# Cross-attention and FFN: three maxima matmuls of a batch change places around the burst of values

## The chip, the cores and the metric

One core of a Trainium2 chip runs the whole kernel. The metric is the device time of one execution in microseconds, the median of several runs.

## The reference

A layer of cross-attention over a long context, followed by a feed-forward layer with one expert. 32 batches, 56 queries and 1500 keys each, width 128, 16 heads of 8.

```
x = x + attention(key=ctx, value=ctx, query=layernorm(x))      # ctx: (32, 1500, 128), x: (32, 56, 128)
    k, v, q = ctx @ Wk + bk, ctx @ Wv + bv, query @ Wq + bq    # split into 16 heads of 8
    attn = softmax(q k^T / sqrt(8)) over the 1500 keys
    out  = (attn v) @ Wo + bo
x = x + relu(layernorm(x) @ W1[1] + b1[1]) @ W2[1] + b2[1]     # the gate always picks expert 1
```

## The kernel before

Every engine has a program of its own, written out by hand; semaphores order them. The work runs in steps, one for each batch b. A step scores batch b (24 score units: 12 tiles of 125 keys, two halves of the heads), and beside it prepares the batches behind: the maxima of batch b+1, which give the shift inside its exponentials, and the transposes and K and V projections of b+1 and b+2. The end of batch b-1 is also finished in it.

A step has four quarters (`slot` 0 to 3 in the code, `SLOTS`), each with six score units n = 0 to 5 (L486). Ahead of unit 2 stands the burst of values: three tiles of probabilities times values (L501, 48 matmuls in the trace), which sum into one bank. Quarters 1 to 3 do the tiles of batch b that the quarter before has scored, quarter 0 the last three tiles of batch b-1. Ahead of unit 4 ("early") and at a quarter's end ("late") stand the projections: transposes (L424) in quarter 0, K projections (L439, L440, L442) in quarters 1 and 2, V projections (L451) in quarters 2 and 3. In quarter 3 the sums of the batch before are turned (L510) ahead of the burst, and at the end its inverse is spread (L518) and the shift of the next batch is turned into rows (L471).

The 24 maxima matmuls of a batch (L463, 500 keys for one pair of heads each) are strewn between these. `MX_PLACES` names the places in a quarter in the order in which PE comes to them: 1 (ahead of unit 1), "sums" and "attend" (both ahead of the burst; the turned sums stand between them), 2 and 3 (ahead of units 2 and 3, so 2 is directly behind the burst), "early" (ahead of the early projections), 4, 5 (ahead of units 4 and 5) and "late" (behind the late projections). `MX_COUNTS` has one row for each quarter: how many maxima stand at each place. The maxima go through three PSUM banks in turn (`X_BANK`), so one waits until VectorE has reduced the third before it.

VectorE (DVE) takes its work in a fixed order too: a reduction for each maximum (L830), the low part of K (L853, `store_k_lo`) ahead of the reductions that `K_LO_AT` names by quarter and number, the inversion of the sums (L814, L816) ahead of a reduction of quarter 3 whose number is counted from `MX_COUNTS`, and, when all 24 are reduced, the split of the shift into three bf16 parts: six small instructions in a chain (L836 to L848). PE's shift rows (L471) wait for the last of these. Then DVE and ScalarE copy the rows (L874, L700) into q_pack, for which the next batch's first scores wait. ScalarE takes the exponentials (L654), and stores the projections (L663, L669, L677). GpSimd splits the context into two parts, copies q_pack (L330) behind the last scores, and issues the q_mx transfers; SP issues the context loads and the k_pack transfers.

Of the kernel before, what the change touches and what calls it, by code (L numbers as in the profile page):

```python
# [42 lines left out]
def xattn_ffn_kernel(nc, x, ctx, Wk, bk, Wv, bv, Wq, bq, Wo, bo, W1, b1, W2, b2, out):  # L43
# [38 lines left out]


    MX_PLACES = (1, "sums", "attend", 2, 3, "early", 4, 5, "late")
    MX_COUNTS = ((0, 0, 0, 1, 1, 1, 1, 1, 1), (1, 0, 1, 1, 1, 0, 1, 1, 1), (1, 0, 1, 1, 1, 1, 1, 1, 0),
                 (1, 1, 1, 1, 0, 0, 0, 0, 0))
    MX_FIRST = [sum(sum(c) for c in MX_COUNTS[:s]) for s in range(SLOTS + 1)]
    assert MX_FIRST[-1] == MX
    K_LO_AT = {(1, 5): 0, (2, 0): 1, (2, 5): 2}
# [3 lines left out]
    with ExitStack() as es:  # L93
# [106 lines left out]
        def inside(b, d=0):  # L200

            return not isinstance(b.n, int) or 0 <= b.n + d < B
# [164 lines left out]
        def _(pe):  # L367
# [87 lines left out]
            def score_max(b1_, n):  # L455
                c, p = n // PAIRS, n % PAIRS
                if c == 0 and p % 2 == 0:
                    pe.wait_ge(q_packed[p // 2], 16 * PACKS * (b1_.n + 1))
                if c in (0, 2) and p % 2 == 0:
                    pe.wait_ge(k_packed[c // 2][p // 2], 16 * PACKS * (b1_.n + 1))  # L460
                if n >= len(X_BANK):
                    pe.wait_ge(max_reduced, MX * b1_.n + n - len(X_BANK) + 1)
                mm(ps[0:PC, X_BANK[n % len(X_BANK)], 0:UC], q_mx[:, b1_.par, p // 2, PC * (p % 2):PC * (p % 2) + PC],  # L463
                   k_pack[0:3 * R, b1_.par, p // 2, UC * c:UC * c + UC],
                   start=True, stop=True).then_inc(max_scored, 1)
# [56 lines left out]
            def step(b, in_first=lambda: None):  # L522
                bm, b1_, b2_ = b.plus(-1), b.plus(1), b.plus(2)

                def maxima(slot, place):
                    if inside(b, 1):
                        at = MX_PLACES.index(place)
                        first = MX_FIRST[slot] + sum(MX_COUNTS[slot][:at])
                        for n in range(first, first + MX_COUNTS[slot][at]):
                            score_max(b1_, n)  # L530
# [222 lines left out]
        def _(dve):  # L753
# [58 lines left out]
            def invert_sums(bm):  # L812
                dve.wait_ge(sums_turned, bm.n + 1)
                vec.reciprocal(inv_sum[:].rearrange("p i j -> p (i j)"), ps[0:PC, B_BANK, 0:PAIRS]).then_inc(sums_inverted, 1)  # L814
                dve.wait_ge(sums_inverted, 2 * bm.n + 1)
                vec.tensor_tensor(inv_mask[:], inv_sum[:].rearrange("p i (j o) -> p i j o", o=1).broadcast_to([PC, 2, G, R]),  # L816
                                  block_mask[:].rearrange("p i (o r) -> p i o r", o=1).broadcast_to([PC, 2, G, R]),
                                  ALU.mult).then_inc(sums_inverted, 1)
# [37 lines left out]
            def step(b, in_first=lambda: None):  # L856
                bm, b1_, b2_ = b.plus(-1), b.plus(1), b.plus(2)
                for slot in range(SLOTS):
                    if slot == 0 and inside(b, -1):
                        store_acc(bm)  # L860
                    for n in range(MX_FIRST[slot], MX_FIRST[slot + 1]):
                        at = slot, n - MX_FIRST[slot]
                        if at in K_LO_AT and inside(b, 2):
                            store_k_lo(b2_, K_LO_AT[at])
                            if K_LO_AT[at] == 1:
                                in_first()
                        if at == (LAST, sum(MX_COUNTS[LAST][:3])) and inside(b, -1):
                            invert_sums(bm)
# [80 lines left out]
```

## Time and profile before

| | us |
|---|---|
| median of 3 runs | 850.24 (849.73 to 850.47) |
| the profiled execution | 850.19 |
| its span, first to last instruction | 848.2 |
| PE busy | 817.0 (96%) |
| DVE busy | 682.9 (81%) |
| ScalarE busy | 552.5 (65%) |
| GpSimd busy | 436.7 (51%) |
| one batch in the middle | 24.25 or 24.35 |

Busy times are unions of the recorded spans; a matmul's recorded end is modelled, and the records of neighbours overlap. The chain of waits gives each matmul only the time by which it carries the row on, so it is the better measure of what a matmul costs.

### The profile page before, as it was taken

The numbers are of one execution on the slowest core, as the hardware profiler recorded it, in microseconds if no ns is written. First come the engines' busy times: TensorE is split into PE (matmuls) and PEld (weight loads), VectorE is DVE, ScalarE is ACT, GpSimd is POOL, SyncE is SP. The second block draws the span as 40 slices with busy tenths as digits, with TensorE's granted clock in tenths as the row PEclk, the third lists the DMA queues.
The fourth block names the chain that finished last, engine by engine and source line by source line (L and its number), as shares of the span: only waits on it lengthen the run. The fifth ranks groups of instructions, "written<-read, shape, count | busy, mean of one in ns | idle before, by whom it ended". The sixth has DMA issues, their size and how long they took to land.

```text
span 848.2 us, 30679 instructions
## 1 busy us (share of the span) xinstructions
PE 817.0 (96%) x10541; PEld 700.7 (83%) x10541; DVE 682.9 (81%) x1354; ACT 552.5 (65%) x1116; POOL 436.7 (51%) x694
## 2 busy tenths in 40 slices
PE   3689999999999999999999999999999999999988
PEld 2368888888888888888888888888888888888875
DVE  4777888888888888888888888888888888888855
ACT  2437666767666667666666767676667676766663
POOL 6755555654446566544465655445656644555000
PEclk9979999999999999999999999999999999999999
DMA  4665555455555654555555445655554455555101
GB/s 141 157 152 128 154 139 143 133 143 139 142 150 131 159 132 129 144 139 143 148 148 141 132 122 135 156 147 147 146 139 131 128 146 140 148 131 125 32 3 44
DMA packets 58720, 112.12 MB, mean 132 GB/s; under 512 B 19490, under 2 KB 42404, under 8 KB 58692
## 3 DMA queue, kind: packets, MB, share of 16 engines
q1 hardware_dynamic: 46404, 100.72, 46.1%
q0 software_dynamic: 12288, 11.03, 5.2%
q8 instruction: 17, 0.28, 0.2%
q14 instruction: 11, 0.09, 0.0%
HBM read 26.02 MB, written 0.92 MB: 32 GB/s over the span
## 4 chain that ended last, share of the span: by engine, by line
PE 93%; DVE 2%; DMA 1%; POOL 1%; ACT 1%; issue 1%; SPq 0%; POOLq 0%
PE ps L463 24%; PE ps L486 20%; PE ps L501 19%; PE ps L451 11%; PE ps L424 5%; PE ps L442 3%; PE ps L439 2%; PE ps L440 2%; PE ps L471 2%; PE ps L518 2%; DMA ctx_rows<-in_ctx_dram 1%; PE ps L510 1%; PE ps L599 1%; PE ps L607 1%; DVE mx L830 1%; POOL q_mx L354 1%
## 5 line engine op out<-in xcount | busy, mean ns | idle before, releaser
L830 DVE TENSOR_REDUCE mx<-ps 112x1 f32<-112x500 f32 x768 | 475.0, 671 | 44.6 <-PE ps L463 39.1
L654 ACT ACTIVATE probs<-ps 125x448 f32<-125x448 f32 x768 | 379.2, 551 | 194.5 <-PE ps L486 193.4
L463 PE MATMUL ps<-k_pack,q_mx 96*112 96x500 f32 x768 | 321.8, 421 | 2.3 <-DVE mx L830 1.1
L486 PEld LDWEIGHTS ps<-q_pack,k_pack 128*125 128x125 f32 x1536 | 262.6, 188 | 31.7 <-ACT probs L654 5.9
L486 PE MATMUL ps<-q_pack,k_pack 128*125 128x224 f32 x1536 | 286.5, 279 | 1.7 <-ACT probs L654 1.7
L354 POOL DMA_DIRECT2D q_mx<-q_diag x384 | 189.8, 502 | 6.9 <-issue 6.2
L501 PE MATMUL ps<-probs,v_ext 125*32 125x112 f32 (+1 forms) x6144 | 173.7, 261 | 0.0
L463 PEld LDWEIGHTS ps<-k_pack,q_mx 96*112 96x112 f32 x768 | 135.8, 177 | 36.7 <-DVE mx L830 17.2
L501 PEld LDWEIGHTS ps<-probs,v_ext 125*32 125x32 f32 (+1 forms) x6144 | 141.3, 104 | 26.3 <-issue 22.0
L330 POOL CAST q_pack<-q_mx 96x896 fp32r<-96x896 f32 x32 | 29.7, 927 | 201.4 <-PE ps L486 196.6
L318 POOL TENSOR_TENSOR c_lo<-ctx_t,c_hi 128x500 fp32r<-128x500 f32 x93 | 117.8, 1267 | 17.4 <-POOL c_hi L315 17.4
L315 POOL CAST c_hi<-ctx_t 128x500 fp32r<-128x500 f32 x93 | 56.2, 604 | 112.7 <-ACT ctx_t L669 101.8
L451 PE MATMUL ps<-wv_sb,ctx_t 128*125 128x128 f32 x768 | 104.8, 280 | 0.0
L451 PEld LDWEIGHTS ps<-wv_sb,ctx_t 128*125 128x125 f32 x768 | 93.2, 191 | 3.1 <-issue 0.2
L677 ACT ACTIVATE k_hi<-ps,bk_sb 128x500 fp32r<-128x500 f32 x96 | 65.5, 682 | 27.8 <-PE ps L442 26.8
L853 DVE SCALAR_TENSOR_TENSOR k_lo<-ps,bk_sb,k_hi 128x500 fp32r<-128x500 f32 x96 | 70.5, 735 | 14.2 <-ACT k_hi L677 12.4
L663 ACT COPY v_ext<-ps 125x512 f32<-125x512 f32 x96 | 56.3, 587 | 29.2 <-PE ps L451 27.6
L669 ACT COPY ctx_t<-ps 128x500 f32<-128x500 f32 x96 | 53.2, 588 | 16.4 <-PE ps L424 12.8
L424 PE MATMUL ps<-ident,ctx_rows 125*128 125x125 f32 x384 | 52.8, 274 | 7.6 <-DMA ctx_rows<-in_ctx_dram 7.6
L424 PEld LDWEIGHTS ps<-ident,ctx_rows 125*128 125x128 f32 x384 | 44.6, 143 | 10.7 <-issue 8.2
L810 DVE COPY acc_sb<-ps 128x224 f32<-128x224 f32 x32 | 12.5, 392 | 41.8 <-PE ps L501 41.8
L442 PE MATMUL ps<-c_lo,wk_hi 128*128 128x500 f32 x93 | 36.5, 393 | 1.1 <-POOL c_lo L318 1.1
(91 smaller groups left out, 513.8 us busy)
## 6 DMA issues: line engine op xcount, KB each, us to landing
k_pack<-k_hi SPq DMA_DIRECT2D x256, 125.0 KB, 2.4
ctx_rows<-in_ctx_dram SPq DMA_DIRECT2D x32, 750.0 KB
k_pack<-k_lo SPq DMA_DIRECT2D x128, 125.0 KB, 2.4
k_pack<-k_hi SPq DMA_DIRECT2D x256, 62.5 KB, 2.0
q_mx<-q_diag POOLq DMA_DIRECT2D x384, 28.0 KB, 2.1
k_pack<-k_lo SPq DMA_DIRECT2D x128, 62.5 KB, 2.0
x_sb<-in_x_dram SPq DMA_DIRECT2D x1, 896.0 KB, 5.4
out_dram<-probs SPq DMA_DIRECT2D x3, 256.0 KB, 2.3
```

The costliest lines, as they stand in the source:

```text
L318: nc.gpsimd.tensor_tensor(c_lo[:, cols], ctx_t[:, b2_.par, cols], c_hi[:, cols].bitcast(F32), ALU.subtract).then_inc(c_lo_made, 1)
L354: pool.dma_start(q_mx[R * term:R * term + R, b2_.par, g].bitcast(F32), q_diag[R * g:R * g + R, part].rearrange("p i q -> p (i q)").bitcast ...
L424: last = nc.tensor.transpose(ps[:, bank, KP * s:KP * s + KP], ctx_rows[:, b2_.par, UT * u + s], ident[0:KP, 0:KP])
L442: mm(ps[:, K_UNIT[u], 0:UC], wk_hi[:], c_lo[:, cols], start=False, stop=True).then_inc(k_projected, 1)
L451: last = mm(ps[0:KP, V_UNIT[u], D * s:D * s + D], ctx_t[:, b1_.par, KP * t:KP * t + KP], wv_sb[:], start=True, stop=True)
L463: mm(ps[0:PC, X_BANK[n % len(X_BANK)], 0:UC], q_mx[:, b1_.par, p // 2, PC * (p % 2):PC * (p % 2) + PC], k_pack[0:3 * R, b1_.par, p // 2, U ...
L486: last = mm(ps[0:KP, S_BANK[half], GC * g:GC * g + GC], k_pack[:, b.par, 2 * half + g, KP * t:KP * t + KP], q_pack[:, b.par, 2 * half + g] ...
L501: last = mm(ps[R * j:R * j + hi - lo, O_BANK, PC * i:PC * i + PC], v_ext[:, b.par, t, j, lo:hi], probs[0:KP, 2 * (t % RING) + j // 2, GC * ...
L654: nc.scalar.activation(probs[0:KP, 2 * (t % RING) + half], ps[0:KP, S_BANK[half], 0:HALF], ACT.Exp, scale=SCALE).then_inc(exped, 1)
L677: nc.scalar.activation(k_hi[:, UC * u:UC * u + UC], ps[:, K_UNIT[u], 0:UC], ACT.Identity, bias=bk_sb[:]).then_inc(k_hi_stored, 1)
L830: vec.tensor_reduce(mx[:, n % PAIRS, n // PAIRS:n // PAIRS + 1], ps[0:PC, X_BANK[n % len(X_BANK)], 0:UC], AX.X, ALU.max).then_inc(max_redu ...
L853: vec.scalar_tensor_tensor(k_lo[:, cols], ps[:, K_UNIT[u], 0:UC], bk_sb[:], k_hi[:, cols].bitcast(F32), ALU.add, ALU.subtract).then_inc(k_ ...
```

## The change

Three numbers of the table move, one in each of quarters 1 to 3. In all three the maximum at "attend", directly ahead of the burst of values, is taken away. Quarter 1 gets one at "early" for it, quarter 2 one at "late", quarter 3 one at place 3. The sum of each quarter stays, so no maximum changes its quarter, its bank or its number, and DVE's order changes only where it follows the numbers inside a quarter.

```diff
     MX_PLACES = (1, "sums", "attend", 2, 3, "early", 4, 5, "late")
-    MX_COUNTS = ((0, 0, 0, 1, 1, 1, 1, 1, 1), (1, 0, 1, 1, 1, 0, 1, 1, 1), (1, 0, 1, 1, 1, 1, 1, 1, 0),
-                 (1, 1, 1, 1, 0, 0, 0, 0, 0))
+    MX_COUNTS = ((0, 0, 0, 1, 1, 1, 1, 1, 1), (1, 0, 0, 1, 1, 1, 1, 1, 1), (1, 0, 0, 1, 1, 1, 1, 1, 1),
+                 (1, 1, 0, 1, 1, 0, 0, 0, 0))
```

PE around the burst of quarter 2, before (L463 a maximum, L486 a pair of score matmuls, L501 the burst):

```order
L486 MATMUL ps<-q_pack,k_pack 125x224 x2
L463 MATMUL ps<-k_pack,q_mx 112x500
L486 MATMUL ps<-q_pack,k_pack 125x224 x2
L463 MATMUL ps<-k_pack,q_mx 112x500
L501 MATMUL ps<-probs,v_ext 32x112 x4
L501 MATMUL ps<-probs,v_ext 17x112 x4
L501 MATMUL ps<-probs,v_ext 32x112 x4
L501 MATMUL ps<-probs,v_ext 17x112 x4
L501 MATMUL ps<-probs,v_ext 32x112 x4
L501 MATMUL ps<-probs,v_ext 17x112 x4
L463 MATMUL ps<-k_pack,q_mx 112x500
```

The burst stands directly behind a maximum. The same place after the change:

```order
L486 MATMUL ps<-q_pack,k_pack 125x224 x2
L463 MATMUL ps<-k_pack,q_mx 112x500
L486 MATMUL ps<-q_pack,k_pack 125x224 x2
L501 MATMUL ps<-probs,v_ext 32x112 x4
L501 MATMUL ps<-probs,v_ext 17x112 x4
L501 MATMUL ps<-probs,v_ext 32x112 x4
L501 MATMUL ps<-probs,v_ext 17x112 x4
L501 MATMUL ps<-probs,v_ext 32x112 x4
L501 MATMUL ps<-probs,v_ext 17x112 x4
L463 MATMUL ps<-k_pack,q_mx 112x500
```

It now stands directly behind a pair of scores, as it does in quarter 0 of both kernels. PE around the burst of quarter 3, before (L510 the turned sums, L451 a V projection):

```order
L463 MATMUL ps<-k_pack,q_mx 112x500
L510 MATMUL ps<-sum_sel,acc_sb 112x4 x2
L463 MATMUL ps<-k_pack,q_mx 112x500
L501 MATMUL ps<-probs,v_ext 32x112 x4
L501 MATMUL ps<-probs,v_ext 17x112 x4
L501 MATMUL ps<-probs,v_ext 32x112 x4
L501 MATMUL ps<-probs,v_ext 17x112 x4
L501 MATMUL ps<-probs,v_ext 32x112 x4
L501 MATMUL ps<-probs,v_ext 17x112 x4
L463 MATMUL ps<-k_pack,q_mx 112x500
L486 MATMUL ps<-q_pack,k_pack 125x224 x4
L451 MATMUL ps<-wv_sb,ctx_t 125x128 x4
```

One maximum follows the burst, the batch's last. After the change:

```order
L463 MATMUL ps<-k_pack,q_mx 112x500
L510 MATMUL ps<-sum_sel,acc_sb 112x4 x2
L501 MATMUL ps<-probs,v_ext 32x112 x4
L501 MATMUL ps<-probs,v_ext 17x112 x4
L501 MATMUL ps<-probs,v_ext 32x112 x4
L501 MATMUL ps<-probs,v_ext 17x112 x4
L501 MATMUL ps<-probs,v_ext 32x112 x4
L501 MATMUL ps<-probs,v_ext 17x112 x4
L463 MATMUL ps<-k_pack,q_mx 112x500
L486 MATMUL ps<-q_pack,k_pack 125x224 x2
L463 MATMUL ps<-k_pack,q_mx 112x500
L486 MATMUL ps<-q_pack,k_pack 125x224 x2
```

The burst stands directly behind the turned sums, and two maxima follow it. DVE from the third low part of K (L853) to the split of the shift (L836 its first step), as a difference:

```order
 L853 SCALAR_TENSOR_TENSOR k_lo<-ps,bk_sb,k_hi 128x500
-L830 TENSOR_REDUCE mx<-ps 112x1 x5
-L814 RECIPROCAL inv_sum<-ps 112x8
-L816 TENSOR_TENSOR inv_mask<-inv_sum,block_mask 112x256
-L830 TENSOR_REDUCE mx<-ps 112x1
+L830 TENSOR_REDUCE mx<-ps 112x1 x4
+L814 RECIPROCAL inv_sum<-ps 112x8
+L816 TENSOR_TENSOR inv_mask<-inv_sum,block_mask 112x256
+L830 TENSOR_REDUCE mx<-ps 112x1 x2
 L836 TENSOR_REDUCE neg_max<-mx 112x8
```

The inversion of the sums goes one reduction forward, and two reductions stand between it and the split. The six reductions from the third low part of K to the split are as many as before, but the two maxima that end quarter 2 (place 5 and "late") are now the first of them, since place 4 of quarter 2 is reduced ahead of the low part of K.

## Rows read from the trace of the kernel before

**Rows 1.** The page: engines' busy time, and the chain by engine.
```profile
PE 817.0 (96%) x10541; PEld 700.7 (83%) x10541; DVE 682.9 (81%) x1354; ACT 552.5 (65%) x1116; POOL 436.7 (51%) x694
...
PE 93%; DVE 2%; DMA 1%; POOL 1%; ACT 1%; issue 1%; SPq 0%; POOLq 0%
```

**Rows 2.** One-batch windows: length, PE, PEld, DVE, ACT, POOL busy, granted clock, DMA.
```profile
309.70:333.95 24.25, 24.25 (x327) 21.14 (x325) 20.31 (x40) 16.68 (x35) 13.28 (x22) 1.00 0.56 143
333.95:358.30 24.35, 24.35 (x328) 21.25 (x326) 20.22 (x40) 16.66 (x35) 13.43 (x22) 1.00 0.54 139
```

**Rows 3.** Waits, 300 to 700 us: total, times, longest (us).
```profile
PEld ps L463 <- DVE mx L830: 7.6, 42, 0.2
```

**Rows 4.** Chain of waits, an even batch: start, length (us), what.
```profile
407.09 0.47 PE ps L463
...
420.08 1.29 PE ps L501 x48
```

**Rows 5.** Chain of waits, quarters 1 to 0 of an odd batch.
```profile
425.71 0.23 PE ps L463
425.95 1.29 PE ps L501 x48
427.23 0.41 PE ps L463
...
431.45 0.37 PE ps L463
431.83 1.29 PE ps L501 x48
...
438.04 0.32 PE ps L463
438.36 1.29 PE ps L501 x48
...
441.37 0.53 PE ps L486 x4
...
443.90 0.43 PE ps L486 x4
444.33 1.29 PE ps L501 x48
```

**Rows 6.** Timeline of DVE, odd batch: start, length, instruction, [idle before <- releaser].
```profile
427.69 1.27 DVE L830 TENSOR_REDUCE mx<-ps 112x1 f32<-112x500 f32 x2 [0.73 <-PE ps L463]
...
429.96 0.74 DVE L853 SCALAR_TENSOR_TENSOR k_lo<-ps,bk_sb,k_hi 128x500 fp32r<-128x500 f32 x1
...
436.50 3.01 DVE L830 TENSOR_REDUCE mx<-ps 112x1 f32<-112x500 f32 x5
...
440.09 0.68 DVE L830 TENSOR_REDUCE mx<-ps 112x1 f32<-112x500 f32 x1
440.81 0.18 DVE L836 TENSOR_REDUCE neg_max<-mx 112x8 f32<-112x24 f32 x1
...
441.96 0.18 DVE L848 CAST shift<-rest 112x8 bf16<-112x8 f32 x1
```

**Rows 7.** Timeline of PE, the same batch.
```profile
427.16 0.48 PE L463 MATMUL ps<-k_pack,q_mx 96*112 96x500 f32 x1
...
427.70 0.39 PE L463 MATMUL ps<-k_pack,q_mx 96*112 96x500 f32 x1
...
428.61 0.39 PE L442 MATMUL ps<-c_lo,wk_hi 128*128 128x500 f32 x1
...
439.58 0.48 PE L463 MATMUL ps<-k_pack,q_mx 96*112 96x500 f32 x1
...
442.26 0.57 PE L471 MATMUL ps<-ident_bf,shift 112*32 112x112 bf16 x8
```

**Rows 8.** Timeline of the first batch, where PE waits for the split of the shift.
```profile
77.51 0.18 DVE L848 CAST shift<-rest 112x8 bf16<-112x8 f32 x1
...
77.75 0.57 PE L471 MATMUL ps<-ident_bf,shift 112*32 112x112 bf16 x8 [0.29 <-DVE shift L848]
```

## The prediction

> **What bounds the kernel now.** I read the page first, then the waits of a stretch in the middle, then two batches as windows, and last the chain and the two engines' timelines of one batch. TensorE (PE) is busy 817 of 848.2 us and holds 93% of the chain [rows 1], so the time is the length of its row of instructions, plus the few places where it waits. A whole batch takes 24.25 us or 24.35 us, in turn, with PE busy for all of it and VectorE (DVE) for about 20.2 us; the granted clock there is 1.00, the 2.4 GHz level [rows 2]. Between 300 and 700 us the weight loads of the maxima matmuls wait 7.6 us for DVE's reductions [rows 3]; in between, DVE idles 0.73 us for a matmul behind burst 1 [rows 6]. So DVE is idle after the bursts and late before them, and PE pays a little for that.
>
> Where it pays is seen in the chain. A maximum costs PE 0.23 us at its usual place, also directly ahead of the burst of quarter 1. Ahead of the burst of quarter 2 it costs 0.47 us in the even batch [rows 4] and 0.37 us in the odd one, and ahead of the burst of quarter 3, behind the sums (L510), 0.32 us [rows 5]. The even and odd batches differ in this one piece: 0.10 us each.
>
> **The change part by part.** Nothing is added or taken away: 24 maxima, 24 reductions and 4 bursts a batch stay. Three maxima go behind the burst. I price each interval from burst to burst.
>
> *Quarter 0 to 1.* The maximum ahead of burst 1 leaves. What is then ahead of that burst is a pair of scores, as it is today at burst 0: there the four scores take 0.43 us and the burst its 1.29 us, and behind a maximum the burst takes 1.29 us as well [rows 5]. Entering the burst from a score costs nothing more. **-0.23 us.**
>
> *Quarter 1 to 2.* The maximum from quarter 1 comes in ahead of the K projection, +0.23 us; the one ahead of burst 2 goes, with its wait: -0.47 us or -0.37 us, mean -0.42 us. Is there a new wait? Count from the start of the first maximum behind burst 1 (427.16 us). PE starts maxima at 0, 0.54 (427.70), then 0.98, 1.90, 2.34, 3.47 and 3.91 us. DVE starts a reduction 0.52 us after a maximum that it waited for (427.69 against 427.16 us), reductions in a row stand 0.585 us apart, and k_lo follows its K projection by 1.35 us (428.61 to 429.96 us) [rows 6, 7]. So the reductions start at 0.52, 1.11, 1.69 and 2.33 us, k_lo at 3.0 us (L442 is now 0.23 us later), reductions at 3.7 and 4.25 us, the second k_lo at 4.84 us and the last reduction at 5.5 us. Each maximum needs the bank of the third before it. The tightest is the third maximum of quarter 2, which starts at 5.74 + 0.98 = 6.72 us and needs a reduction that ends at 6.15 us. No wait. **-0.19 us.**
>
> *Quarter 2 to 3.* The maximum comes in behind the V projection, +0.23 us, and the one between the sums and burst 3 goes, -0.32 us. On DVE, a reduction now stands ahead of the third k_lo, where DVE idles today, so k_lo moves by some 0.1 us; its readers (the sums, and the k_pack transfers, which SP issues behind the last scores) come over 1 us later. The same walk has the bank of the last maximum ahead of the sums free 0.3 us early. What no row shows is the burst directly behind the sums. The two ends: it begins when the chain lets the sums end (438.04 us), so that all 0.32 us is saved, or it begins no sooner than it does today behind the maximum (438.36 us), so that nothing is [rows 5]. I take the first, as the burst starts on the end of what stands ahead of it, behind scores and behind a maximum. **-0.09 us**, up to +0.23 us.
>
> *Quarter 3 to the next 0.* Here the change costs. Today one maximum follows burst 3, and it is the last of its batch. Its reduction starts 0.51 us after it (440.09 against 439.58 us), the first of the six small steps that split the shift starts 0.72 us later, and the last of them ends at 442.14 us, 1.33 us on; PE starts the shift rows (L471) at 442.26 us [rows 6, 7]. That is 0.12 us after DVE is done. Where PE did wait for this split, in the first batch, it started 0.06 us after it (77.69 to 77.75 us) [rows 8]. So PE arrives 0.06 us behind DVE today and is not held up. With the change two maxima follow the burst. Both are there early (0 and 0.54 us), but their reductions are one after the other: the second starts at 0.51 + 0.59 = 1.10 us, the split ends at 1.10 + 0.72 + 1.33 = 3.15 us, and PE may start the shift rows at 3.21 us. Today it does at 442.26 - 439.58 = 2.68 us. PE itself, with one maximum more and without the 0.10 us that the later scores (0.53 us for four, against 0.43) [rows 5] now lose to ScalarE, would be there at 2.68 + 0.23 - 0.10 = 2.81 us. **+0.53 us**: 0.13 us of work and 0.40 us of waiting. The inversion of the sums, which the diff moves one reduction forward on DVE, falls into the burst and frees DVE before 0.51 us. Behind the wait stand on PE the V projection and the next batch's scores, in order, so nothing fills it and nothing after it gets it back. The shift copies keep their distance to it; GpSimd's copy of q_pack waits for the last scores, which come earlier than the shift; its q_mx transfers wait for maxima of a step before.
>
> Here a rule speaks against the change. Reductions in a row stand (3.01 - 0.68) / 4 = 0.58 us apart, though one is recorded with 0.68 us [rows 6]. The Trainium skill, "VectorE: DVE Perf Modes", section "The DRAIN you can't avoid", says that the next operation starts only when the pipe is empty. With 0.68 us for the step the last term would be +0.62 us; with the row's 0.585 us it is +0.53 us, and the row is taken.
>
> **The sum.** -0.23 - 0.19 - 0.09 + 0.53 = +0.02 us a batch. Thirty batches have it whole (1 to 29, and 0 and 30 about half each): +0.6 us. At the head no bursts run, and the last batches without projections wait for DVE today; I put both at 0, ±0.5 us. The profiled execution took 850.19 us, 2.0 us more than its span, and the median is 850.24 us, so they agree. 848.2 + 0.6 + 2.0 = **850.8 us**. 0.2% is 1.7 us, or 0.06 us a batch, and is about what a measurement of this kernel can tell from no change.
>
> **The rivals.**
> 1. *The wait goes and no other comes.* If the split still met PE in time, the last term would be +0.13 us, the sum -0.38 us a batch, 848.2 - 11.4 + 2.0 = 838.8 us. For it: DVE idles around the bursts [rows 6]. Against it: DVE cannot start the last reduction before the one ahead of it, and there are 0.06 us to spare. It needs 0.34 us from somewhere. 0.05.
> 2. *Each gain is a little larger or the wait a little smaller*, by over 0.08 us a batch in all: 846 to 848 us. 0.12.
> 3. *Slower: the burst behind the sums is entered late.* Leaving a burst costs 0.18 us (a maximum behind it takes 0.41 us, others 0.23) [rows 5]. If the entry from the short sums matmuls costs as much, 30 x 0.18 = 5.4 us: 856.2 us; from 0.04 us on it decides the sign. For it: the maximum there, 500 columns long, may cover something now. Against it: no entry in the rows shows a cost. The Trainium skill, "TensorEngine Tiling (Array Packing)", section "Key Properties", says that changing the tiling mode drains the engine, which would hold for entering as for leaving. 0.15.
> 4. *Slower: the two reductions stand 0.68 us apart*, as the DRAIN rule has it: 30 x 0.09 = 2.7 us more, 853.5 us. 0.08.
> 5. *Slower: DVE's backlog.* It now idles ahead of each burst's end with less behind it, and takes six reductions and two k_lo between bursts 1 and 2. If k_lo holds up the row by over 0.3 us more than I walked, the maxima ahead of the sums wait, 0.1 to 0.25 us a batch: 854 to 858 us. 0.12.
>
> **How the numbers follow.** The forecast, a draw within 1.7 us of 850.2, has 0.48. Faster: rivals 1 and 2, 0.17. Slower: rivals 3 to 5, 0.35. The range takes in rivals 2 to 5 but not 1, nor the upper end of 3: 846.5 to 857 us. The likeliest case's own range is 849 to 852 us.
>
> **What would show it.** In the chain after: no maximum ahead of a burst above 0.25 us, and from burst to burst, beginning with quarter 0 to 1, 5.64, 5.74, 6.44 and 6.50 us (the sum is 24.32 us, and even and odd batches get equal), where today's rows give 5.87, 5.88, 6.53 and 5.97 us [rows 4, 5]. In the waits a line of L471 for DVE's L848 with about 0.4 us a batch must appear, and that of L463 for DVE must go. Rival 1 is right if the first of these lines is missing; rival 3 if the burst behind the sums starts over 0.04 us later than the sums end; rival 4 if the two reductions behind burst 3 start 0.68 us apart; rival 5 if the maxima ahead of the sums still wait. The forecast is wrong where the four intervals together leave 24.25 to 24.37 us.

## The result: 2.6% slower, and the profile after

The changed kernel takes 871.07 us (median of 4 runs, 870.55 to 875.74) against 850.09 us before (4 runs, 849.73 to 850.47). The ratio is 1.026, with an interval from 1.0237 to 1.0282. The forecast was a draw, 850.8 us, with a range up to 857 us. It was wrong: the time lies 14 us above the range.

The page after, with the same instructions as before (busy time by engine; the chain by engine; the chain by line):

```profile
span 868.6 us, 30679 instructions
...
PE 810.5 (93%) x10541; PEld 706.6 (81%) x10541; DVE 698.6 (80%) x1354; ACT 553.5 (64%) x1116; POOL 436.7 (50%) x694
...
PE 82%; DVE 11%; issue 3%; POOL 1%; DMA 1%; ACT 1%; SPq 0%; DVEq 0%; POOLq 0%
PE ps L463 22%; PE ps L501 19%; PE ps L486 16%; PE ps L451 7%; PE ps L424 5%; DVE mx L830 4%; DVE shift L848 3%; PE ps L442 2%; PE ps L439 2%; PE ps L440 2%; PE ps L471 2%; DMA ctx_rows<-in_ctx_dram 1%; PE ps L510 1%; PE ps L599 1%; DVE shift L840 1%
```

PE is busy 6.5 us less than before, and the span is 20.4 us longer. DVE has gone from 2% to 11% of the chain [rows 1], and its busy time has risen by 15.7 us although it runs the same 1354 instructions. So some of DVE's instructions got longer. The list by line names two steps of the split that it did not have before: L848, the last cast, a tile of 112 x 8 numbers, holds 3% of the time, and L840, the first cast, 1%.

Two batches as windows (length, then busy time of PE, PEld, DVE, ACT, POOL, granted clock, DMA):

```profile
398.90:424.60 25.70, 24.08 (x329) 21.34 (x328) 21.49 (x39) 16.90 (x35) 15.09 (x24) 1.00 0.55 140
424.60:448.90 24.30, 23.98 (x329) 21.30 (x327) 20.28 (x39) 16.58 (x34) 11.63 (x20) 1.00 0.51 133
```

The odd batch takes 24.30 us, between the 24.25 and 24.35 us of [rows 2] and close to the forecast (24.32 us). The even one takes 1.4 us more, at the same granted clock of 1.00, the 2.4 GHz level. Both have new PE waits, since PE is busy for 24.0 to 24.1 us of each. The waits say for what (300 to 700 us: total, times, longest):

```profile
PEld ps L471 <- DVE shift L848: 18.3, 16, 1.8
...
PE ps L471 <- DVE shift L848: 15.5, 16, 1.6
```

The wait of L463 for DVE's reductions [rows 3] is gone from this stretch. The wait of L471 for the split, which was forecast at 0.4 us a batch, comes to 15.5 us in 16 batches, with one of up to 1.6 us.

The timeline at the end of an even batch, with DVE, GpSimd (POOL) and PE together:

```profile
422.44 0.18 DVE L844 CAST shift<-rest 112x8 bf16<-112x8 f32 x1
422.66 0.17 DVE L846 TENSOR_TENSOR rest<-rest,shift 112x8 f32<-112x8 f32 x1
422.86 0.93 POOL L330 CAST q_pack<-q_mx 96x896 fp32r<-96x896 f32 x1 [6.20 <-PE ps L486]
422.87 1.48 DVE L848 CAST shift<-rest 112x8 bf16<-112x8 f32 x1
...
423.75 0.55 POOL L335 TENSOR_TENSOR q_diag<-q_hi,head_mask 128x224 fp32r<-128x224 f32 x1
...
424.27 0.55 POOL L335 TENSOR_TENSOR q_diag<-q_lo,head_mask 128x224 fp32r<-128x224 f32 x1
...
424.40 0.37 PE L471 MATMUL ps<-ident_bf,shift 112*32 112x112 bf16 x4 [1.62 <-DVE shift L848]
```

and at the end of the odd batch behind it:

```profile
448.26 0.17 DVE L846 TENSOR_TENSOR rest<-rest,shift 112x8 f32<-112x8 f32 x1
...
448.46 0.18 DVE L848 CAST shift<-rest 112x8 bf16<-112x8 f32 x1
...
448.70 0.57 PE L471 MATMUL ps<-ident_bf,shift 112*32 112x112 bf16 x8 [0.32 <-DVE shift L848]
448.85 0.93 POOL L330 CAST q_pack<-q_mx 96x896 fp32r<-96x896 f32 x1 [6.60 <-PE ps L486]
```

In the odd batch the cast takes 0.18 us, is done before GpSimd's copy of q_pack (L330) starts, and PE waits 0.32 us. In the even batch the copy starts at 422.86 us, 7 ns before the cast by the records. The same cast then takes 1.48 us: it ends at 424.35 us, 0.05 us after GpSimd's first product (L335) ended at 424.30. PE waits 1.62 us. This holds in 14 of the 32 batches, each time with a cast of 1.47 to 1.49 us and a copy that starts 6 to 22 ns before it. The group over the whole run (busy us, mean ns) shows it too:

```profile
L848 DVE CAST shift<-rest 112x8 bf16<-112x8 f32 x32 | 24.0, 751 | 1.1
```

A mean of 751 ns, where the other 18 batches have 185, is the sign to look for: one group of equal instructions with two durations.

Where the burst of values starts tells what became of each interval (the chain, from burst 3 of the even batch to burst 3 of the odd one):

```profile
418.37 0.30 PE ps L510 x4
418.67 1.29 PE ps L501 x48
419.96 0.43 PE ps L463
...
422.87 1.49 DVE shift L848
424.40 0.57 PE ps L471 x8
...
426.47 1.29 PE ps L501 x48
...
432.12 1.29 PE ps L501 x48
...
437.83 1.29 PE ps L501 x48
...
443.98 0.30 PE ps L510 x4
444.28 1.29 PE ps L501 x48
```

From quarter 0 to 1, 1 to 2 and 2 to 3 it is 5.65, 5.71 and 6.45 us here; the medians over all batches are 5.65, 5.73 and 6.45 us. From quarter 3 to the next 0 (the turn, below) it is 6.49 us in the odd batches and 7.80 us (418.67 to 426.47) in the even ones: 1.3 us more, which is what the cast grew by (1.48 less 0.185).

The 20.4 us of the two spans divide like this. The 31 intervals of quarter 0 to 1 and the 32 each of 1 to 2 and 2 to 3 give back 4.8, 5.6 and 3.0 us, the first burst comes 4.7 us earlier (56.9 against 61.7 us), and the end is 0.4 us shorter. The early start is not shown to come from the change: before, the granted clock was 0.83, 0.59 and 0.84 from 40 to 50, 50 to 56 and 56 to 62 us, and after it was 1.00 in all three; the kernel before with one wait added (below) has its first burst at 59.3 us. Quarter 3 to 0 costs 38.86 us: some 31 x 0.52 = 16.1 us are the forecast term of work and wait, 14 x 1.3 = 18.2 us the blocked cast, and some 4.5 us remain. They lie in four of the 14 long turns, which take 8.75 to 9.08 us. Behind the wait the granted clock was lower there (windows behind the long cast at 321.4 us, columns as above):

```profile
322.90:325.00 2.10, 2.05 (x16) 1.96 (x17) 1.45 (x3) 0.53 (x1) 0.47 (x1) 0.68 0.40 97
325.00:328.00 3.00, 3.00 (x55) 2.60 (x55) 0.12 (x2) 1.47 (x3) 0.00 (x0) 0.66 0.42 104
```

0.68 and 0.66 mean that part of each window ran at the 1.2 GHz level. The interval behind such a turn is longer too (5.96 to 6.29 us, where 5.65 is usual); together the four cost some 6.4 us.

### The profile page after: what moved, and what is told of

Read it like the earlier page. It is cut to its first block, busy times and chain, and to the rows that moved or that the text cites. A ratio compares the mean times of both kernels' runs of the same rounds, so it can differ in the third digit from the quotient of the medians.

```text
span 868.6 us, 30679 instructions
## 1 busy us (share of the span) xinstructions
PE 810.5 (93%) x10541; PEld 706.6 (81%) x10541; DVE 698.6 (80%) x1354; ACT 553.5 (64%) x1116; POOL 436.7 (50%) x694
## 4 chain that ended last, share of the span: by engine, by line
PE 82%; DVE 11%; issue 3%; POOL 1%; DMA 1%; ACT 1%; SPq 0%; DVEq 0%; POOLq 0%
PE ps L463 22%; PE ps L501 19%; PE ps L486 16%; PE ps L451 7%; PE ps L424 5%; DVE mx L830 4%; DVE shift L848 3%; PE ps L442 2%; PE ps L439 2%; PE ps L440 2%; PE ps L471 2%; DMA ctx_rows<-in_ctx_dram 1%; PE ps L510 1%; PE ps L599 1%; DVE shift L840 1%
## 5 line engine op out<-in xcount | busy, mean ns | idle before, releaser
L463 PE MATMUL ps<-k_pack,q_mx 96*112 96x500 f32 x768 | 318.9, 417 | 2.7 <-DVE mx L830 1.8
L486 PEld LDWEIGHTS ps<-q_pack,k_pack 128*125 128x125 f32 x1536 | 269.1, 189 | 33.1 <-ACT probs L654 5.7
L486 PE MATMUL ps<-q_pack,k_pack 128*125 128x224 f32 x1536 | 287.3, 276 | 2.1 <-ACT probs L654 2.1
L501 PE MATMUL ps<-probs,v_ext 125*32 125x112 f32 (+1 forms) x6144 | 175.6, 263 | 0.0
L463 PEld LDWEIGHTS ps<-k_pack,q_mx 96*112 96x112 f32 x768 | 135.4, 176 | 33.8 <-issue 24.8
L501 PEld LDWEIGHTS ps<-probs,v_ext 125*32 125x32 f32 (+1 forms) x6144 | 143.1, 104 | 12.3 <-issue 1.0
L330 POOL CAST q_pack<-q_mx 96x896 fp32r<-96x896 f32 x32 | 29.7, 928 | 191.1 <-PE ps L486 185.2
L451 PE MATMUL ps<-wv_sb,ctx_t 128*125 128x128 f32 x768 | 106.0, 282 | 0.0
L451 PEld LDWEIGHTS ps<-wv_sb,ctx_t 128*125 128x125 f32 x768 | 94.0, 192 | 3.0
L853 DVE SCALAR_TENSOR_TENSOR k_lo<-ps,bk_sb,k_hi 128x500 fp32r<-128x500 f32 x96 | 70.1, 731 | 2.1 <-ACT k_hi L677 0.3
L810 DVE COPY acc_sb<-ps 128x224 f32<-128x224 f32 x32 | 12.5, 392 | 48.3 <-PE ps L501 48.3
L471 PE MATMUL ps<-ident_bf,shift 112*32 112x112 bf16 x256 | 18.1, 214 | 30.0 <-DVE shift L848 30.0
```

What stands on the lines that cost most here:

```text
L451: last = mm(ps[0:KP, V_UNIT[u], D * s:D * s + D], ctx_t[:, b1_.par, KP * t:KP * t + KP], wv_sb[:], start=True, stop=True)
L486: last = mm(ps[0:KP, S_BANK[half], GC * g:GC * g + GC], k_pack[:, b.par, 2 * half + g, KP * t:KP * t + KP], q_pack[:, b.par, 2 * half + g] ...
L501: last = mm(ps[R * j:R * j + hi - lo, O_BANK, PC * i:PC * i + PC], v_ext[:, b.par, t, j, lo:hi], probs[0:KP, 2 * (t % RING) + j // 2, GC * ...
L853: vec.scalar_tensor_tensor(k_lo[:, cols], ps[:, K_UNIT[u], 0:UC], bk_sb[:], k_hi[:, cols].bitcast(F32), ALU.add, ALU.subtract).then_inc(k_ ...
```

## The experiments

Two theories. **S**: the cast of the split and GpSimd's copy and products keep each other out; whichever starts first runs, and the other waits for its end. **T**: the cast is only slow because it now falls beside other busy work (PE, ScalarE, transfers). Each run was compared with the kernel before on the same chip (849.81 to 850.39 us).

### GpSimd's copy waits for the split

```diff
                     if inside(b, -1):
                         pool.wait_ge(scored, 2 * KT * b.n)
+                    if inside(b):
+                        pool.wait_ge(shift_split, b.n + 1)
                     pool.sem_inc(gate, 1)
```

This is the changed kernel with that one wait added. The two lines shift those behind them by 2, so L850 is the cast here.

> The changed kernel, in which GpSimd's copy of q_pack (L330) also waits until DVE has split the shift. Theory S, one at a time: the last cast of the split (L848, SBUF to SBUF) cannot run while GpSimd's copy and q_diag products run, because the change makes the split 0.5 us later and the copy does not move. Then L848 takes 0.185 us in all batches instead of 1.48 us in every second one, the turn from burst 3 to burst 0 is 6.49 us in all batches, no granted clock falls in mid-run, and the time is 868.6 - 14 x 1.30 - 6 (four drops of the clock) = about 844 us of span, 846 us. Theory T, GpSimd is not the cause: the last cast is slow because it now runs beside other work of PE, ScalarE or the DMA queues. Then every second turn stays at 7.8 us and the time at 870 us.

848.07 us, ratio 0.999 (0.9971 to 1.0008). The timeline of an even batch:

```profile
416.25 0.18 DVE L850 CAST shift<-rest 112x8 bf16<-112x8 f32 x1
...
416.49 0.52 PE L473 MATMUL ps<-ident_bf,shift 112*32 112x112 bf16 x7 [0.32 <-DVE shift L850]
416.72 0.93 POOL L332 CAST q_pack<-q_mx 96x896 fp32r<-96x896 f32 x1 [6.70 <-DVE shift L850]
```

The cast takes 185 ns in all 32 batches, the turn from quarter 3 to 0 takes 6.49 or 6.50 us in all but the first two and the last two, which are shorter, and none is longer than its neighbours. The whole loss went with the copy moved away, while PE, ScalarE and the transfers beside the cast stayed. So the copy and what follows it on GpSimd are the cause, as S has it, and T falls. This run is also the forecast without the missing piece: against before, the sums over all batches of the four intervals changed by -6.8, -5.4, -2.9 and +16.3 us, +1.2 us together, where +0.6 us was forecast.

### The change in quarters 1 and 2 alone, and in quarter 3 alone

```diff
-    MX_COUNTS = ((0, 0, 0, 1, 1, 1, 1, 1, 1), (1, 0, 1, 1, 1, 0, 1, 1, 1), (1, 0, 1, 1, 1, 1, 1, 1, 0),
-                 (1, 1, 1, 1, 0, 0, 0, 0, 0))
+    MX_COUNTS = ((0, 0, 0, 1, 1, 1, 1, 1, 1), (1, 0, 0, 1, 1, 1, 1, 1, 1), (1, 0, 0, 1, 1, 1, 1, 1, 1),
+                 (1, 1, 1, 1, 0, 0, 0, 0, 0))
```

> Quarters 1 and 2 of the change alone; quarter 3 as before. Both theories: the gains stay (-0.22 us into burst 1, -0.20 us into burst 2 as a mean), burst 3 comes 0.23 us later for the maximum at the end of quarter 2, the turn from burst 3 to burst 0 stays at 5.97 us since the split keeps its place, L848 takes 0.185 us: -0.19 us a batch, 30 x 0.19 = 5.7 us, 844.4 us; up to 5 us less if the start of the kernel gets shorter as it did in the changed one. If the moves of quarters 1 and 2 were part of the cost, it would be over 850 us.

842.35 us, ratio 0.993 (0.9906 to 0.9953). The intervals are 5.64, 5.73, 6.77 and 5.97 us: gains of 0.23 and 0.2 us, a loss of 0.23 us for the maximum that came in behind the V projection, and an untouched turn. The copy starts 0.44 or 0.84 us after the cast does, as before, and nothing is blocked.

```diff
-                 (1, 1, 1, 1, 0, 0, 0, 0, 0))
+                 (1, 1, 0, 1, 1, 0, 0, 0, 0))
```

> Quarter 3 of the change alone; quarters 1 and 2 as before. Both theories: all of the loss is here. Burst 3 comes 0.3 us earlier, the turn to burst 0 takes 6.49 us, and 7.8 us in every second batch: 30 x 0.2 + 15 x 1.3 = 26 us, and 6 us more if the granted clock falls again: 872 to 882 us. If the loss needs all three moves, it is near 856 us (30 x 0.2).

884.4 us, ratio 1.0429 (1.04 to 1.0457). The intervals are 5.88, 5.87 or 5.98, and 6.21 us, and the turn is 6.49 us in odd batches and 7.79 us or more in even ones, with a mean cast of 787 ns. So the whole loss sits in quarter 3. It is larger than expected because seven of the 14 long turns, not four, took over 8 us (8.34 to 9.01). Behind the first of them the granted clock was 0.77 and 0.60 (windows, columns as above):

```profile
177.80:180.00 2.20, 2.20 (x19) 2.11 (x20) 1.57 (x3) 0.79 (x2) 0.41 (x1) 0.77 0.45 110
180.00:183.00 3.00, 3.00 (x53) 2.52 (x53) 0.19 (x1) 1.20 (x3) 0.00 (x0) 0.60 0.38 94
```

### Making the two meet in the kernel before: inconclusive

```diff
                     if inside(b, -1):
                         pool.wait_ge(scored, 2 * KT * b.n)
+                    if inside(b):
+                        pool.wait_ge(shift_step, 5 * b.n + 3)
```

This is the kernel before with a wait of the copy for the middle of the split, which should have brought both together.

> The kernel before, all maxima at their old places, but GpSimd's copy of q_pack also waits until the third of the six steps of the split is done, so that it starts in the middle of the split in every batch. Theory S: a later step of the split (L846 or L848) takes about 1.3 us longer in all batches, PE waits for it at L471, the turn from burst 3 to burst 0 grows from 5.97 to about 7.2 us, and the time by 30 x 1.25 = 37 us, to 887 us or more if the granted clock falls. Theory T: the steps keep their 0.17 to 0.19 us and the time stays at 850 us.

850.03 us, ratio 1.0024 (1.0002 to 1.0045). They did not meet: the scores still come last, so the added wait only moved the copy from 0.44 to 0.52 us behind the cast's start. Only in the first batch did they fall together, and there the cast took 1.33 us. What it did show is that an added wait that is already satisfied costs GpSimd some 0.08 us (0.09 us in the odd batches). The next run uses that.

### A nudge of 0.07 us

```diff
                     if inside(b, -1):
                         pool.wait_ge(scored, 2 * KT * b.n)
+                    if inside(b):
+                        pool.wait_ge(shift_step, 5 * b.n + 1)
```

This is the changed kernel with a wait that is already satisfied (the first step of the split, over 0.8 us earlier), put in only for the time that it takes.

> The changed kernel with one more wait on GpSimd ahead of the copy of q_pack, for the first step of the split, which is done about 1 us before; all it does is to start the copy 0.085 us later (as the extra wait did in the kernel before, 0.44 to 0.524 us). Theory S as a lock (who starts first keeps the other out): the copy starts 0.075 us behind the last cast in place of 0.008 us ahead of it, L848 takes 0.185 us in all batches, the copy is the one that waits, and the time is 848 us, 22 us less for a nudge of 0.085 us. If GpSimd and DVE only slow each other while both run, L848 stays long and the time above 860 us.

848.61 us, ratio 0.9989 (0.997 to 1.0008). The timeline of an even batch:

```profile
416.32 0.18 DVE L850 CAST shift<-rest 112x8 bf16<-112x8 f32 x1
...
416.39 0.93 POOL L332 CAST q_pack<-q_mx 96x896 fp32r<-96x896 f32 x1 [6.33 <-DVE rest L848]
```

The copy starts 0.07 us after the cast instead of 7 ns before it. They still overlap for 0.12 us, yet the cast takes its 185 ns in every batch. So it is the order of the starts that decides, and 0.07 us of it is worth some 22 us (871.07 less 848.61). One part of S does not show: the copy does not wait for the end of the cast, but takes its usual 0.93 us.

### Only the products wait

```diff
+                if inside(b):
+                    pool.wait_ge(shift_split, b.n + 1)
                 for part, q in enumerate((q_hi, q_lo)):
                     nc.gpsimd.tensor_tensor(
                         q_diag[:, part],
```

The changed kernel, with the copy left where it is and the first product held until the split is done.

> The changed kernel, in which only GpSimd's two q_diag products behind the copy (L335) wait for the split, not the copy. Theory S: L848 is now kept out by the copy alone, 0.93 + 0.185 = 1.1 us in place of 1.48 us, in every second batch; the long turn falls from 7.8 to 7.4 us and the time by 14 x 0.38 = 5 us, to about 865 us. If the copy alone decides, L848 stays at 1.48 us; if the products alone do, it falls to 0.185 us and the time to 848 us.

859.48 us, ratio 1.0109 (1.0076 to 1.0142).

```profile
420.18 0.93 POOL L330 CAST q_pack<-q_mx 96x896 fp32r<-96x896 f32 x1 [6.23 <-PE ps L488]
420.19 0.95 DVE L850 CAST shift<-rest 112x8 bf16<-112x8 f32 x1
...
421.34 0.55 POOL L337 TENSOR_TENSOR q_diag<-q_hi,head_mask 128x224 fp32r<-128x224 f32 x1 [0.23 <-DVE shift L850]
```

The cast is as long as the copy, 0.95 us against 0.93, and no longer 1.48. 1.1 us and 865 us were expected: the cast's own 0.185 us does not come on top of the copy. The remaining 0.53 us were the first product, which slipped in ahead of the waiting cast. The even turn takes 7.27 us in all 14 batches; here PE's wait was up to 1.1 us, and no turn was longer than the others.

### Versions without the late split

**One step less.** The last subtraction writes its bf16 result itself, so the cast goes (the counts that the other steps wait for follow).

```diff
-                vec.tensor_tensor(rest2[:], rest1[:], shift[:, :, 1], ALU.subtract).then_inc(shift_step, 1)
-                dve.wait_ge(shift_step, 5 * b1_.n + 5)
-                vec.tensor_copy(shift[:, :, 2], rest2[:]).then_inc(shift_split, 1)
+                vec.tensor_tensor(shift[:, :, 2], rest1[:], shift[:, :, 1], ALU.subtract).then_inc(shift_split, 1)
```

> The changed kernel with one step less in the split of the shift: the last subtraction writes its bf16 result straight into shift, and the last cast (L848) goes. Theory S: the split ends 0.21 us earlier, just ahead of GpSimd's copy, so nothing is blocked; PE's wait falls from 0.40 to 0.19 us, and the turn from burst 3 to burst 0 is 6.28 us in all batches: 30 x 0.21 = 6 us under the 848 us of the run in which the copy waits, 842 us. Theory T: whatever slows the end of the split slows the new last step too, every second turn stays above 7.5 us, 865 us.

841.46 us, ratio 0.9915 (0.9887 to 0.9942); the turn is 6.29 us, the copy starts 0.19 us after the start of the last step in even batches, as that step (0.195 us) ends, and nothing is blocked.

**One maximum to the front of quarter 0.** Quarter 3 keeps the single maximum behind its burst, and one of its four goes ahead of burst 0.

```diff
-    MX_COUNTS = ((0, 0, 0, 1, 1, 1, 1, 1, 1), ...
-                 (1, 1, 0, 1, 1, 0, 0, 0, 0))
+    MX_COUNTS = ((1, 0, 0, 1, 1, 1, 1, 1, 1), ...
+                 (1, 1, 0, 1, 0, 0, 0, 0, 0))
```

> Quarters 1 and 2 as in the change; in quarter 3 the maximum ahead of the burst goes too, but to the start of the next batch's quarter 0 (ahead of score unit 1) and all maxima one number on, so that one maximum follows burst 3 as before. Both theories: the three gains stay and the split keeps its place and its distance to GpSimd's copy (0.44 and 0.84 us); the turn from burst 3 to burst 0 grows by the one maximum only, 5.97 + 0.23 = 6.20 us. Sum 5.65 + 5.73 + 6.45 + 6.20 = 24.03 us, 0.27 us under before: 30 x 0.27 = 8 us, 842 us, or 840 us with the shorter start that other kernels showed. If the early maximum waits for VectorE or for data, it is 845 us or more.

852.22 us, ratio 1.0028 (1.0012 to 1.0044): a miss. The turn went to 6.20 us as expected, but quarter 0 to 1 takes 5.93 or 6.02 us and not 5.65. DVE's timeline shows why:

```profile
421.91 0.39 DVE L810 COPY acc_sb<-ps 128x224 f32<-128x224 f32 x1 [1.48 <-PE ps L501]
422.22 1.25 DVE L830 TENSOR_REDUCE mx<-ps 112x1 f32<-112x500 f32 x2
```

The early maximum is reduced only behind DVE's copy of the accumulator (L810), which waits 1.48 us for burst 0. Its bank so comes free late, and the third maximum behind it in the ring of three banks waits 0.21 us for it with its weight load.

**One maximum to the end of quarter 0.** The same, but the maximum goes to "late" of quarter 0.

```diff
-    MX_COUNTS = ((0, 0, 0, 1, 1, 1, 1, 1, 1), ...
-                 (1, 1, 0, 1, 1, 0, 0, 0, 0))
+    MX_COUNTS = ((0, 0, 0, 1, 1, 1, 1, 1, 2), ...
+                 (1, 1, 0, 1, 0, 0, 0, 0, 0))
```

> As the run with the first maximum early, but the extra maximum of quarter 0 stands at its end, the second of two at late, where no reduction has to wait behind the copy of acc_sb. Theory S: 0 to 1 takes 5.65 + 0.23 = 5.88 us, then 5.73, 6.45 and 5.97 us, since only one maximum follows burst 3: 24.03 us against 24.30, no blocked cast, 30 x 0.27 = 8 us, 841 us or a little less. If VectorE falls behind in quarter 0, the first interval is over 6 us and the time 844 us or more.

837.65 us, ratio 0.9865 (0.9842 to 0.9887), better than both kernels. The chain of one batch, burst 0 to the next burst 0:

```profile
414.09 1.29 PE ps L501 x48
...
419.97 1.29 PE ps L501 x48
...
425.73 1.29 PE ps L501 x48
...
432.17 1.29 PE ps L501 x48
...
438.14 1.29 PE ps L501 x48
```

The batch takes 24.05 us. Quarter 0 to 1 costs its 0.23 us more (5.88 us), and the turn is back at 5.97 us, with one maximum behind burst 3 and no wait for the split.

**Two steps side by side.** One step less, as above, and the second part of the split is taken straight from neg_max and the first part, so that it needs no wait for the remainder.

```diff
-                vec.tensor_copy(shift[:, :, 1], rest1[:]).then_inc(shift_step, 1)
+                vec.tensor_tensor(shift[:, :, 1], neg_max[:], shift[:, :, 0], ALU.subtract).then_inc(shift_step, 1)
```

> As the run with one step less in the split, and the second cast is replaced by a second subtraction that writes bf16 and waits for nothing new, so that two steps of the chain stand side by side. The split ends 0.04 to 0.1 us earlier still: the turn from burst 3 to burst 0 is 6.2 to 6.25 us in place of 6.29 us, and the time 1 to 3 us under that run. The copy still starts after the last step has begun, so nothing is blocked. If the new step takes longer than it saves, the turn stays at 6.29 us or more.

838.01 us, ratio 0.986 (0.9838 to 0.9883), also better than both, with a turn of 6.18 us and three intervals as after the change. Its first batch shows one more instruction blocked, a subtraction (its usual time is 0.195 us):

```profile
51.12 0.93 POOL L330 CAST q_pack<-q_mx 96x896 fp32r<-96x896 f32 x1 [2.89 <-DMA q_mx<-q_diag]
51.27 1.35 DVE L845 TENSOR_TENSOR shift<-rest,shift 112x8 bf16<-112x8 f32 x1
```

## Why the prediction was wrong, point by point

**Quarter 0 to 1, 1 to 2, 2 to 3: right.** 5.64, 5.74 and 6.44 us were forecast, and 5.65, 5.73 and 6.45 us came. The walk over the banks held (L463 no longer waits for DVE), and so did the choice where no row spoke: the burst starts at 418.67 us, when the sums (418.37 + 0.30) end.

**The wait of L471 for the split: right in the odd batches.** The turn of 6.50 us came as 6.49 us. The two reductions behind burst 3 take 1.26 us together, so they start 0.59 us apart, and PE starts 0.05 us after the cast ends (448.46 + 0.18 to 448.70). The wait itself is 0.32 us, where 0.40 us was worked out.

**The step that failed** is in *Quarter 3 to the next 0*, the sentence "GpSimd's copy of q_pack waits for the last scores, which come earlier than the shift", and with it "Thirty batches have it whole". The sentence says rightly what the copy waits for, and it was used to say that the delay holds nothing else up. It was not followed to its end: what comes earlier than the split and does not move with it can come to lie beside it. The numbers were there. In the trace before, the copy starts 0.44 us after the last cast starts in the even batches (0.84 us in the odd ones):

```profile
417.72 0.19 DVE L848 CAST shift<-rest 112x8 bf16<-112x8 f32 x1
...
418.16 0.93 POOL L330 CAST q_pack<-q_mx 96x896 fp32r<-96x896 f32 x1 [6.66 <-PE ps L486]
```

The forecast itself moved the split's end from 2.56 us (442.14 - 439.58) to 3.15 us, by 0.59 us, and PE's row, which the copy follows, by 0.13 us. So the cast comes 0.46 us later relative to the copy, and 0.44 - 0.46 = -0.02 us puts the copy just ahead of it. It came out 6 to 22 ns ahead. In the odd batches 0.84 - 0.46 = 0.38 us remain, and 0.38 to 0.41 us came in the steady part; that is why only every second batch is hit. That the 0.46 us met a gap of just 0.44 us was bad luck. Why the copy starts 0.40 us later in the odd batches is not shown.

What that means also stood in the trace before, in the first batch, where copy and split fall together:

```profile
50.45 0.93 POOL L330 CAST q_pack<-q_mx 96x896 fp32r<-96x896 f32 x1 [2.70 <-DMA q_mx<-q_diag]
50.58 1.36 DVE L844 CAST shift<-rest 112x8 bf16<-112x8 f32 x1
...
51.35 0.55 POOL L335 TENSOR_TENSOR q_diag<-q_hi,head_mask 128x224 fp32r<-128x224 f32 x1
51.87 0.55 POOL L335 TENSOR_TENSOR q_diag<-q_lo,head_mask 128x224 fp32r<-128x224 f32 x1
...
51.98 0.47 DVE L846 TENSOR_TENSOR rest<-rest,shift 112x8 f32<-112x8 f32 x1
```

A cast of 1.36 us and a subtraction of 0.47 us, where the others of their lines take 0.185 and 0.172 us. The Trainium skill, "SBUF — State Buffer", section "Who interferes with whom", has the rule for it: DVE's second pair of ports is GpSimd's too, the one that issues first holds it for its whole instruction, and the other is blocked, not merely slowed; it names casts, in the modes that use both pairs, and DVE operations with two inputs in SBUF, among those that can be hit. This case's traces agree where the copy comes first, with a cast of 1.48 us and a subtraction of 1.35 us beside it. Where a step of the split came first, by 1 to 32 ns, they show less: it held the copy up for 0.04 us at most, not for the 0.185 us of a cast. The missing rival was this: the cast falls behind the copy in every second batch and takes 0.93 + 0.55 us. 14 x 1.3 = 18.2 us would have made 850.8 into 869 us. The forecast also left out what the clock costs behind the long waits, 6.4 us in this trace. With both, and less the 4.7 us by which the first burst came earlier, the sum is 870.7 us, where the profiled execution took 870.55 us.

**The rivals.** Rival 1 fell, since L471 waits in every batch. So did rival 3 (the burst behind the sums starts as they end, so entering it cost nothing), rival 4 (the reductions stand 0.59 us apart, not 0.68 us) and rival 5 (the maxima ahead of the sums do not wait). None of the rivals that ended slower is the reason why it is slower. Rival 2's range, 846 to 848 us, is about where the kernel goes once the copy is held back (848.07 us), but 2 us are no more than a measurement can tell from no change.

## What to carry to other kernels

When a step moves later, list not only who waits for it, but what on other engines stands still and now runs beside it; GpSimd's copies and DVE's short casts and subtractions are such a pair here, and a distance between two starts that shrinks to about zero is a warning. Look in the trace before, head and tail included, for a group of equal instructions with one that is many times as long: it shows the price of a collision that the steady part does not have yet. Keep short chains that PE waits for clear of long GpSimd instructions, by order or by a semaphore, rather than by some hundredths of a microsecond of luck.

## What the runs showed of the hardware that was not expected

- A cast of 112 x 8 numbers, 0.185 us, was held for 1.48 us by a GpSimd copy that by the records started 8 ns earlier, and by a product that GpSimd started behind the copy while the cast was waiting (0.95 us when the product was held back). In batch 1 of the changed kernel the copy came 7 ns after the cast: the cast took 184 ns, and the copy 0.96 us instead of 0.93.
- Both sides are sharp. A cast that starts 6 to 178 ns after the copy, in four of the kernels here, ends 1.49 to 1.51 us after the copy's start, wherever it began, some 0.04 us after the product's end. A copy that starts 1 to 32 ns after a step of the split ends 0.97 us after that step's start, so its usual 0.93 us begin 0.04 us behind the step's start.
- A wait that is already satisfied is not free on GpSimd: it moved the copy's start by 0.07 to 0.09 us.
- The granted clock fell behind some PE waits of 1.6 us (four of 14 after the change, seven of 14 with quarter 3 alone, by the long turns) and, by the equal turns, behind none of 1.1 us. Why some of the long waits and not the others stays open; no run varied it alone.
- Entering the burst of values directly behind the short sums matmuls costs PE nothing that the chain shows.
